# Experts' gate logits: from sixteen four-column matmul instructions a batch to sixteen products with a sum on VectorE

## What was changed

The gates' weights, 1024 words, are loaded once to every partition, early in the self attention's stage, into a part of the constants' tile that no later stage reads. VectorE multiplies each normalised row (`nat`, not transposed) with the weights of each gate and sums the products in the same instruction: four row tiles by four gates, 256 elements each. Row and weights are walked in the order that the transposed layout has, so the weights are read with a step of eight words. The logits stand in VectorE's order right after the second expert's down sums; ahead of the first batch they stand before the split of the transposed rows. TensorE's gate matmuls and their turns in the ring of banks are gone; two groups of down matmuls count one turn more, so that the ring's count stays 27 a batch.

```diff
-            sp.dma_start(experts["gate_w"], gate_t).then_inc(experts["w_dma"], 16)
...
+            sp.dma_start(experts["gate_rows"], experts["gate_t"].rearrange("p k e -> (p k e)").partition_broadcast(P))\
+                .then_inc(experts["w_dma"], 16)
             with sp.Fori(0, B - 1) as b:
                 store_batch(b)
...
-    M_FRONT, S_FRONT = KT + TT + 1, KT
-    M_U, S_U = M_FRONT + HT + 4 * TT, S_FRONT + 2 * HT + 3 * HT + KT + HT
+    M_FRONT, S_FRONT = TT + 1, KT
+
+    M_U, S_U = M_FRONT + HT + 4 * TT + 2, S_FRONT + 2 * HT + 3 * HT + KT + HT
...
+        def turns(name, tt):
+
+            return 2 if tt == TT - 1 and name in ("e1_down", "e2_l4") else 1
...
-            def gates(mr):
-                bank = mr.acquire()
-                for tt in range(TT):
-                    for kt in range(KT):
-                        last = mm(bank[:, 4 * tt:4 * tt + 4], natT[:, kt, tt * P:(tt + 1) * P], gate_w[:, kt, :],
-                                  start=kt == 0, stop=kt == KT - 1)
-                last.then_inc(m_sems[0], 2)
-                mr.skip()
...
             rows_transposed(sr, 0)
-            sr.wait_released(sr.n)
-            gates(mr)
...
                 down("e2_l4", h0, mr)
-                if more:
-                    sr.wait_released(natT_done)
-                    gates(mr)
                 sr.wait_released(sr.n)
                 down("e3_out", h1, mr)
...
-            def logits(v, mr, slot):
+            def logits(v, slot, b):
 
                 g = lg[:, slot]
-                bank = mr.take()
-                mr.skip()
-                dve.tensor_scalar(g, bank[:, 0:4 * TT].rearrange("p (t e) -> p t e", e=4), FLT_MAX, -FLT_MAX,
-                                  ALU.min, ALU.max).then_inc(m_sems[1], 2)
-                mr.wait_released(mr.n)
+                v.settle()
+                dve.wait_ge(nat_ready, b + 1)
+                apart(dve, waits_apart)
+                by_gate = gate_rows.rearrange("q (p k e) -> q e k p", k=KT, e=4)
+                for tt in range(TT):
+                    row = nat[:, tt, :].rearrange("q (k p) -> q k p", k=KT)
+                    for e in range(4):
+                        v.step(dve.tensor_tensor_reduce(gate_junk[:, e], row, by_gate[:, e], 1.0, 0.0, ALU.mult, ALU.add,
+                                                        g[:, tt, e:e + 1]))
+                    v.settle()
+                v(dve.tensor_scalar(g, g, FLT_MAX, -FLT_MAX, ALU.min, ALU.max))
                 v(dve.tensor_reduce(l1[:], g, AX.X, ALU.max))
...
             rows_nat(v, 0)
-            logits(v, mr, 0)
+            logits(v, 0, 0)
             split_tiles(v, natT, natT_hi, natT_lo, KT, 0)
...
                 down(mr, u, 1)
+                if more:
+                    logits(v, 1 - u, b + 1)
                 split_tiles(v, h1, h1_hi, h1_lo, HT, b * S_U + (S_FRONT + S_L2))
...
                 down(mr, u, 2)
-                if more:
-                    logits(v, mr, 1 - u)
                 down(mr, u, 3)
```

More of the change, by code:

```diff
@@ L1866, in expert_phase @@
         n2w = row_c[:, 4 * D:5 * D]
-        down_w, wo, gate_w, w_hi, w_lo = (experts[n] for n in ("down_w", "wo", "gate_w", "w_hi", "w_lo"))
+        down_w, wo, gate_rows, w_hi, w_lo = (experts[n] for n in ("down_w", "wo", "gate_rows", "w_hi", "w_lo"))
+        gate_junk = experts["junk"]
         o_raw, spread, x2, x1, in_dma = inputs
@@ L1987, in down @@
                                   start=kt == 0, stop=kt == kts - 1)
-                    last.then_inc(m_sems[0], 1)
+                    last.then_inc(m_sems[0], turns(name, tt))
+                if turns(name, TT - 1) > 1:
+                    mr.skip()
             sr, mr = Ring(pe, m.s_banks, s_sems, S_U, 0), Ring(pe, m.m_banks, m_sems, M_U, 0)
@@ L2022, in experts_of_batch @@
                     rows_transposed(sr, b + 1)
-                natT_done = sr.n
                 pe.wait_ge(tile_split, b * SPLITS + (2 * KT + 2 * HT))
@@ L2156, in down @@
             def down(mr, slot, e):
+                name = tuple(DOWN_AT)[e]
                 for tt in range(TT):
@@ L2161, in down @@
                     dve.scalar_tensor_tensor(acc[:, slot, tt, ZERO_COLS:D], bank[:, 0:DOUT], lg[:, slot, tt, e:e + 1],
-                                             acc[:, slot, tt, ZERO_COLS:D], ALU.mult, ALU.add).then_inc(m_sems[1], 1)
+                                             acc[:, slot, tt, ZERO_COLS:D], ALU.mult, ALU.add)\
+                        .then_inc(m_sems[1], turns(name, tt))
+                if turns(name, TT - 1) > 1:
+                    mr.skip()
             def split_tiles(v, src, hi, lo, tiles, uses):
@@ L2173, in split_tiles @@
                         .then_inc(tile_split, 1)
-            v, mr = Chain(dve, dve_steps, 36, 0), Ring(dve, m.m_banks, m_sems, M_U, 0)
+            v, mr = Chain(dve, dve_steps, 53, 0), Ring(dve, m.m_banks, m_sems, M_U, 0)
             outputs(0)
@@ L2183, in sums_of_batch @@
             def sums_of_batch(b, u, more, stored):
-                v, mr = Chain(dve, dve_steps, 46, b), later_ring(dve, m.m_banks, m_sems, M_U, M_FRONT, b)
-                v.base = b * 46 + 36
+                v, mr = Chain(dve, dve_steps, 63, b), later_ring(dve, m.m_banks, m_sems, M_U, M_FRONT, b)
+                v.base = b * 63 + 53
                 for t in range(HT):
@@ L2272, in xattn_ffn_kernel @@
             "w_lo": kept_sb(ctx, "w_lo", [P, SPLIT_WORDS], F32R), "down_w": kept_sb(ctx, "down_w", [P, 4 * HT * DOUT]),
-            "wo": kept_sb(ctx, "experts_wo", [P, KT, DOUT]), "gate_w": kept_sb(ctx, "gate_w", [P, KT, 4]),
+            "wo": kept_sb(ctx, "experts_wo", [P, KT, DOUT]), "gate_rows": consts["row_c"][:, 0:4 * D], "gate_t": gate_t,
         }
@@ L2276, in xattn_ffn_kernel @@
         experts["h2"] = kept["wqkv"][:, :, 0:S]
+        experts["junk"] = kept["wo"].bitcast(BF16).rearrange("p k (e j n) -> p (k e) j n", j=KT, n=P)
         for name in ("split_dma", "w_dma"):
```

## The program it belongs to

```python
xf = _rms(x, n2_w).reshape(-1, C)                 # rows of 256
logits = jnp.nan_to_num(xf @ gate_w.T)            # gate_w: 4 x 256
probs = jax.nn.softmax(logits, axis=-1)
topv, topi = jax.lax.top_k(probs, K)              # K = 2
topv = topv / (topv.sum(-1, keepdims=True) + 1e-08)
wts = jnp.zeros((N, E), x.dtype).at[jnp.arange(N)[:, None], topi].add(topv)
o0 = _gelu(xf @ e0_up.T) @ e0_down.T
o1 = jax.nn.silu(xf @ e1_w1.T) * (xf @ e1_w2.T) @ e1_down.T
o2 = _gelu(_gelu(_gelu(xf @ e2_l1.T) @ e2_l2.T) @ e2_l3.T) @ e2_l4.T
o3 = _gelu(_gelu(xf @ e3_down.T) @ e3_up.T) @ e3_out.T
moe = wts[:, 0:1] * o0 + wts[:, 1:2] * o1 + wts[:, 2:3] * o2 + wts[:, 3:4] * o3
return x + moe.reshape(B, T, C).at[:, :, :M].set(0.0)
```

## Baseline

| what | value |
|---|---|
| median of three runs | 3019.22 us (3018.92 to 3020.79) |
| profiled execution: time, span | 3019.63 us, 3017.9 us |
| PE busy | 2564.3 us (85%) |
| DVE busy | 1977.6 us (66%) |
| ACT busy | 1699.5 us (56%) |
| stretch of 2750 to 2825 us (experts): PE busy | 70.23 of 75 us |
| same stretch: DVE busy, ACT busy | 31.93, 20.09 us |
| same stretch: granted TensorE clock | 1.00 |

### Profiler output for the unedited kernel

The page is one execution under the profiler, slowest core; times in us unless marked ns, Lnnn a source line. Parts: engine busy times, 40 slices in busy tenths (PEclk is TensorE's granted clock), DMA queues, the critical chain, the costliest instruction groups (busy, mean ns, idle before and its releaser), DMA issues. The chain is left out here.

```text
span 3017.9 us, 48749 instructions
## 1 busy us (share of the span) xinstructions
PE 2564.3 (85%) x15934; PEld 1497.3 (50%) x15934; DVE 1977.6 (66%) x4762; ACT 1699.5 (56%) x3085; POOL 147.7 (5%) x127
## 2 busy tenths in 40 slices
PE   5888799988898888888865666499997999999999
PEld 4666533333333333333224555344444788888787
DVE  3554789889889999899425666488886443433342
ACT  3554167777777777777724777566664222222222
POOL 2111100000000000000001111300000000000000
PEclk9999689999999999999967888699998999999999
DMA  5889563344333333343016443444344011111100
GB/s 202 321 311 318 155 153 67 68 75 76 72 82 68 68 68 68 72 76 80 9 47 218 158 149 118 110 108 108 99 112 115 22 35 35 35 35 35 35 7 8
DMA packets 102785, 301.61 MB, mean 100 GB/s; under 512 B 25012, under 2 KB 43236, under 8 KB 98660
## 3 DMA queue, kind: packets, MB, share of 16 engines
q1 hardware_dynamic: 97635, 284.88, 34.5%
q0 software_dynamic: 5008, 14.96, 1.5%
HBM read 174.74 MB, written 122.55 MB: 99 GB/s over the span
## 5 line engine op out<-in xcount | busy, mean ns | idle before, releaser
L1014 ACT ACTIVATE cross_probs<-psum 128x512 f32<-128x512 f32 (+1 forms) x1664 | 866.1, 602 | 315.3 <-PE psum L889 314.4
L1041 DVE TENSOR_REDUCE cross_mx<-psum 128x1 f32<-128x512 f32 x1536 | 952.9, 682 | 88.4 <-PE psum L874 69.1
L889 PE MATMUL psum<-cross_q_stack,cross_k_stack 50*128 50x512 f32 (+1 forms) x1248 | 473.1, 459 | 90.9 <-ACT cross_probs L1014 86.9
L874 PE MATMUL psum<-cross_k_stack,cross_q_stack 50*128 50x512 f32 (+1 forms) x1536 | 476.7, 411 | 0.7 <-DVE cross_mx L1041 0.7
L889 PEld LDWEIGHTS psum<-cross_q_stack,cross_k_stack 50*128 50x128 f32 (+1 forms) x1248 | 206.9, 185 | 512.3 <-ACT cross_probs L1014 457.0
L2048 ACT ACTIVATE expert_h<-psum 128x512 f32<-128x512 f32 x192 | 114.9, 598 | 437.0 <-PE psum L1977 436.9
L908 PE MATMUL psum<-cross_probs,cross_v_aug 128*17 128x512 f32 (+1 forms) x2496 | 339.8, 617 | 0.0
L1788 DVE CUSTOM_DVE_ANT_0 self_junk<-psum,causal_q 128x128 bf16<-128x128 f32 (+3 forms) x534 | 242.3, 487 | 37.1 <-PE psum L1671 23.5
L874 PEld LDWEIGHTS psum<-cross_k_stack,cross_q_stack 50*128 50x128 f32 x1536 | 235.3, 189 | 10.6 <-DVE cross_mx L1041 7.4
L1770 ACT ACTIVATE self_probs<-psum 128x256 f32<-128x256 f32 (+3 forms) x512 | 187.9, 446 | 70.5 <-PE psum L1735 69.3
L1986 PE MATMUL psum<-kept_down_w,expert_h 128*128 128x192 f32 x1024 | 178.9, 333 | 8.1 <-DVE expert_acc L2161 8.0
(11 more groups left out here) (197 smaller groups left out, 3751.3 us busy)
## 6 DMA issues: line engine op xcount, KB each, us to landing
cross_k_stack<-scratch_k SPq DMA_DIRECT2D x144, 200.2 KB, 7.1
scratch_k<-prep_k_part SPq DMA_DIRECT2D x32, 801.0 KB, 9.4
scratch_q<-prep_q_stack SPq DMA_DIRECT2D x8, 2048.0 KB, 13.6
prep_mask_b<-mask POOLq DMA_DIRECT2D x9, 1601.0 KB, 7.1
scratch_v<-prep_v_aug SPq DMA_DIRECT2D x8, 1768.0 KB, 7.9
self_k_stack<-scratch_ks SPq DMA_DIRECT2D x36, 384.0 KB, 4.0
self_q_stack<-scratch_qs SPq DMA_DIRECT2D x36, 384.0 KB, 4.8
prep_ctx_sb<-ctx_t SPq DMA_DIRECT2D x8, 1601.0 KB, 16.8
```

What stands on the lines that cost most here:

```text
L874: last = mm(out, q_stack[g][half(e), r, t * P:(t + 1) * P], k_stack[g][half(e), r, lo:lo + w], start=not masked, stop=True, skip_group_che ...
L889: mm(bank[0:r, :], k_stack[g][half(hh), hh // 2, j * P:j * P + r], q_stack[g][half(hh), hh // 2, :], start=not masked, stop=True, skip_gro ...
L1014: act.activation(probs[0:r, step % SLOTS, hh, :], bank[0:r, :], ACT.Exp)\
L1041: dve.tensor_reduce(mx[:, tt * HG + 2 * pair + e, c:c + 1], bank[:, 0:WIDE], AX.X, ALU.max)\
```

## Forecast, written ahead of the run

The prediction took TensorE, busy almost without a break in the experts' stage, as the path that sets the end: 3019.2 - 12.9 (gates removed) + 1.5 (slower start) = 3008 us, range 3003.5 to 3017.

## On the chip

Run time stayed within half a per cent, down by 0.38%.

The changed kernel takes 3010.3 us (median of nine runs) beside 3020.8 us for the kernel before on the same chips (nine runs). The ratio is 0.9962, 95% interval 0.9945 to 0.9978: 0.38% faster, about 10.5 us. Single runs scatter by more than ten microseconds, so the stages are compared inside the traces.

A forecast was written before the change was run, and what follows sets the result against it.

The forecast's parts named there:

- the gates' time on TensorE: Experts' stage, between two groups of down matmuls: removing the gates' sixteen instructions saves 1.84 us in each of seven batches, 12.9 us.
- the products are hidden in the steady batches: VectorE after the second expert's down sums: logits of 6.7 us end near 2646.3, before the split's last cast at 2650.97.
- the size of the product: On VectorE, each 256-element product with sum takes 0.35 us like the sum of squares; sixteen take 5.6 us.
- main rival: Gates' weights read at 32-byte stride: some 0.27 us more per product, logits 11 us, total about 3016 us; chance 0.3.
- the rival's delay of the split by 0.6 us a batch: Steady batches, strided weights: logits end at 2650.6 and push the split by about 0.6 us a batch; chance 0.3.
- The prediction's slowest case: A product takes 0.75 us: logits of 13 us delay split 2.6 us a batch, start 6 us; about 3030 us, slower 0.08.
- the logits even with before: Ahead of the first batch: logits on VectorE would end near 2340.6, where before they ended at 2340.86.
- a slower start of TensorE: Ahead of the first batch: TensorE idles longer before its first layer, allowed 1.5 us.

## Looking back

### Why the prediction was right, and which of its steps were not

The main cause is the gates' time on TensorE. Where they stood, TensorE was busy on both sides, and the next group of matmuls began 1.84 us after them; seven batches had them, so the prediction took off 12.9 us. From the first expert matmul on the experts' stage became 12.9 us shorter in the traces (1.77 in the first batch, 10.93 in the six periods behind it, each from one output store to the next, and 0.18 in the last). With the gates' matmuls put back into the changed kernel, unused, its stage grew by 13.8 us and the kernel was as slow as before (ratio 1.0017, 0.9999 to 1.0036). That the two sums of 12.9 agree so well is in part luck: five periods gained 1.92 to 1.97 us instead of 1.84, one only 1.25, and the last batch gained 0.18 though neither kernel has gates there.

That the products are hidden in the steady batches was right, with a margin that was wrong. The prediction gave a product 0.35 us, as for the sum of squares, so that the logits of 6.7 us would end 4.7 us ahead of the last cast of the split, which waits for ScalarE. A product took 0.58 to 0.59 us there, the logits 10.4 us. That still fitted, but only just: without the products the six steady periods summed to 497.54 us beside 497.76, and with four products more a later batch took 2.4 us longer, their whole time.

The step that failed is the size of the product. The sum of squares that it was taken from reads contiguous words; the gates' weights are read with a step of 32 bytes. With contiguous weights a product repeated every 0.35 us as forecast; with steps of 16 and 32 bytes it took 0.54 us ahead of the first batch. The prediction had this as its main rival at 0.27 us more per product and 0.3 of the chances; measured were 0.19 more at the start and 0.23 to 0.24 in the steady batches, and the rival's delay of the split by 0.6 us a batch didn't come. The Trainium skill (SBUF — State Buffer, "Door 1: The DMA port swizzle") says that each access crossing to a new line of 16 bytes pays a penalty; the traces agree, at 0.19 us for 256 elements. The prediction's slowest case, a product of 0.75 us, adds up to 3032 us by its own terms and not to 3030; nothing rests on it.

Ahead of the first batch the prediction called the logits even with before and added 1.5 us for a slower start of TensorE, a size that no row gave. The term was mis-sized, and for the wrong reason: the stretch from the start of the normalising to the first expert matmul grew by 2.91 us, from 10.79 to 13.70, and with contiguous weights it was 10.58. So sixteen products, 0.19 us longer each, make 3.0 us. A slower start shows only behind that matmul, and it is small: in the four microseconds from there the granted clock was 0.53, beside 0.64 before, and the twentieth matmul came 6.23 us after the first, beside 5.81. That 0.4 us lies within the first batch's 1.77. The sum then reads 12.9 less 2.9: 10.0 us in the traces, 10.5 us between the medians, where 11.2 us was forecast. That the total came this near, although the 1.5 us were allowed for another thing than the 2.9 us that came, is luck too.

The second batch gained only 1.25 us because of where a fall of the clock lay. In the kernel before and in the changed one the granted clock fell there: it is 0.83 of full speed over the same ten microseconds of the batch in both, and 0.50 in the lowest two. In the changed kernel the fall caught the last four matmuls of the projection of the next rows, for which VectorE waits, and they took 1.62 us; before, it began about as they ended, and they took 1.00 us. First the kernel before, then the changed one:

```profile
...
2461.19 1.00 PE L1947 MATMUL psum<-kept_experts_wo,kept_o_raw 128*128 128x192 f32 x4 [2.00 <-DVE kept_x_in L2094]
...
2462.30 0.36 DVE L2094 TENSOR_TENSOR kept_x_in<-psum,kept_x_in 128x192 f32<-128x192 f32 x1 [0.63 <-PE psum L1947]
...
```

```profile
...
2460.21 1.62 PE L1955 MATMUL psum<-kept_experts_wo,kept_o_raw 128*128 128x192 f32 x4 [2.00 <-DVE kept_x_in L2089]
...
2461.93 0.36 DVE L2089 TENSOR_TENSOR kept_x_in<-psum,kept_x_in 128x192 f32<-128x192 f32 x1 [1.25 <-PE psum L1955]
...
```

VectorE waited 0.62 us longer, and the period was 83.51 us beside 82.73 for a later one; before, it was 84.76 beside 84.66. With contiguous weights the clock stayed at 1.00 there and the period was 82.69 us. Without the steady products the clock fell as well and the period was 83.41 us, so the steady products aren't the cause; why the clock falls there was not found.

One part stays open: a later steady period became 1.92 us shorter or a little more, where the gates' instructions account for 1.84, and putting them back cost 2.08. Up to 0.2 us of a batch goes with the gates without being their own time. In the last batch, which has no gates in any kernel, 25 matmuls in a row took 5.83 us in the kernel before and with the gates put back, and 5.80 us in the changed kernel. Why is not known.

### What to carry to other kernels

Work moved from a saturated engine to an idle one was worth here its whole time on the first, and it cost nothing on the second where it ended before the next instruction that others wait for; read that end from the rows, with the duration of an instruction that reads its operands at the same step. Look apart at the batch ahead of the loop, where nothing hides the moved work. Lay a small operand out in the order in which the vector engine walks it: here contiguous weights shortened the start by 3.1 us, in a kernel whose logits were other sums, since its words were not put in the row's order.

### What the runs showed of the hardware

A product with a sum of 256 fp32 elements on VectorE repeated every 0.35 us with both operands contiguous, and every 0.54 us with one of them at a step of 16 or of 32 bytes. With 32 bytes it rose to 0.58 us while TensorE and ScalarE were busy beside it; with 16 bytes and with contiguous words it didn't rise. The walk with 32 bytes was also the one in two dimensions, so which of the two goes with the rise is not separated. Two contiguous stretches in place of one cost nothing.
